# A conv thread that runs over the end of the loop body, and a ternary product with tokens as the stationary operand

**Profiler page.** One profiled execution on the slowest core, in us unless ns is written; L12 is line 12 of the kernel. 1 busy time (PEld: TensorE's weight loads), 2 busy tenths in 40 slices (PEclk: granted clock), 3 DMA queues, 4 the chain that ended last, 5 costly groups with the idle time before them and its releaser, 6 DMA issues.

```text
span 2555.9 us, 54000 instructions
## 1 busy us (share of the span) xinstructions
PE 2275.5 (89%) x21540; PEld 1762.1 (69%) x21540; DVE 1834.8 (72%) x4601; ACT 1445.0 (57%) x3347; POOL 575.6 (23%) x931
## 2 busy tenths in 40 slices
PE   1557999999999999999999999999999999999988
PEld 0345777777777777777777777777777777776756
DVE  5776678767777876876787677777768767767654
ACT  3654655556565555656565565656556555655634
POOL 0111222222122222212222221222223122222202
PEclk9658898998999899898999989998998989999979
DMA  4310000000000000000000000000000000000000
GB/s 161 123 37 10 20 20 11 11 20 20 20 20 20 11 10 20 20 20 20 20 11 11 20 20 20 20 19 11 11 20 20 20 20 19 11 4 9 1 10 10
DMA packets 83114, 57.47 MB, mean 22 GB/s; under 512 B 67888, under 2 KB 67888, under 8 KB 80944
## 3 DMA queue, kind: packets, MB, share of 16 engines
q1 hardware_dynamic: 82864, 54.02, 7.5%
HBM read 35.14 MB, written 18.87 MB: 21 GB/s over the span
## 4 chain that ended last, share of the span: by engine, by line
PE 65%; DVE 23%; ACT 8%; issue 2%; DMA 1%; POOL 0%; SPq 0%; ACTq 0%; DVEq 0%; POOLq 0%
PE banks L500 39%; PE banks L584 3%; PE banks L553 3%; PE banks L568 3%; PE banks L595 3%; PE banks L599 3%; PE banks L511 3%; PE banks L652 2%; PE banks L574 2%; PE banks L545 2%; DVE qT_b L1374 2%; PE banks L520 2%; DVE ln_stats_a L1194 1%; DVE qT_b L1382 1%; ACT work_a L974 1%
## 5 line engine op out<-in xcount | busy, mean ns | idle before, releaser
L500 PE MATMUL banks<-region_b,hi_w 128*128 128x288 f16 x2048 | 400.9, 296 | 0.0
L900 POOL TENSOR_TENSOR region_b<-qT_b,region_b 128x288 f16<-128x288 f32 x256 | 195.5, 770 | 603.7 <-ACT region_b L1117 603.7
L500 PE MATMUL banks<-region_b,lo_w 128*128 128x288 f16 x1024 | 302.6, 296 | 0.0
L500 PE MATMUL banks<-xT_hi_b,hi_w 128*128 128x288 f16 x1024 | 297.9, 291 | 1.0 <-DVE xT_lo_b L1223 1.0
L500 PE MATMUL banks<-xT_lo_b,hi_w 128*128 128x288 f16 x1024 | 297.6, 291 | 0.0
L500 PE MATMUL banks<-xT_hi_b,lo_w 128*128 128x288 f16 x1024 | 297.0, 290 | 0.0
L500 PEld LDWEIGHTS banks<-region_b,hi_w 128*128 128x128 f16 x2048 | 208.1, 103 | 56.8
L1098 ACT ACTIVATE h_steps<-banks,descale 128x288 int16<-128x288 f32 x256 | 127.1, 496 | 139.2 <-PE banks L500 139.2
L1269 DVE TENSOR_REDUCE row_max_b<-banks 72x16 f32<-72x576 f32 x128 | 95.9, 749 | 137.8 <-PE banks L553 133.4
L838 POOL TENSOR_TENSOR work_a<-kvT_a,pair 128x288 f32<-128x288 f32 x128 | 88.8, 699 | 382.0 <-PE banks L584 225.3
L1111 ACT ACTIVATE qT_b<-qT_b 128x288 f32<-128x288 f32 x256 | 111.7, 436 | 105.4 <-DVE qT_b L1374 105.4
(11 more groups left out here) (296 smaller groups left out, 6544.9 us busy)
## 6 DMA issues: line engine op xcount, KB each, us to landing
kvT_a<-conv_out SPq DMA_DIRECT2D x64, 144.0 KB, 3.4
out_tokens<-region_b SPq DMA_DIRECT2D x16, 576.0 KB, 3.7
after_attention_a<-in_x SPq DMA_DIRECT2D x13, 576.0 KB, 3.7
conv_out<-after_attention_a SPq DMA_DIRECT2D x13, 576.0 KB, 2.9
region_b<-in_w SPq DMA_DIRECT2D x6, 1024.0 KB, 4.7
region_b<-in_q SPq DMA_DIRECT2D x2, 1024.0 KB, 5.2
lo_w<-in_o SPq DMA_DIRECT2D x2, 1024.0 KB, 9.3
lo_w<-in_w SPq DMA_DIRECT2D x2, 1024.0 KB, 4.8
```

Source lines behind the costliest of these rows:

```text
L500: r = mm(dst, wp[:, c, cols], xp[:, c, :], start=(c == 0 and k == 0), stop=(c == chunks - 1 and k == 2))
L900: pool.tensor_tensor(al[:, g, :], hs[:, g % FB, :], ah[:, g, :], ALU.subtract).then_inc(al_ok.sem, 1)
```

**Timings so far.**

| What | Value |
|---|---|
| time, median of 3 | 2554.2 us (2553.57 to 2554.92) |
| profiled execution: time, span | 2557.64 us, 2555.9 us |
| TensorE matmul busy | 2275.5 us (89%) |
| VectorE busy | 1834.8 us (72%) |
| ScalarE busy | 1445.0 us (57%) |
| GpSimd busy | 575.6 us (23%) |
| chain that ended last | TensorE 65%, VectorE 23%, ScalarE 8% |

**Computes.**

```python
x = x + _L0_conv_ref(_gn(x), ...)
x = x + _L1_conv_ref(_gn(x), ...)
t = _to_tokens(x)
t = t + _L2_attn_ref(_ln_t(t), ...)      # causal attention, 16 heads
t = t + _L2_ffn_ref(_ln_t(t), weight)    # ternary weights, activations in 8-bit steps
t = t + _L3_attn_ref(_ln_t(t), ...)      # grouped attention, 32 heads on 8
t = t + _L3_ffn_ref(_ln_t(t), W1, W2)    # 512 -> 2048 -> 512, gelu in steps

# _L2_ffn_ref
w_quant = jnp.clip(_ste_round(weight / w_scale), -1.0, 1.0)
a_scale = jnp.clip(jnp.max(jnp.abs(x), axis=-1, keepdims=True), 1e-08, None)
x_quant = jnp.clip(_ste_round(x * (Q_MAX / a_scale)), -Q_MAX, Q_MAX)
y = jnp.einsum('bsi,oi->bso', x_quant, w_quant)
y = y * (w_scale * (a_scale / Q_MAX))
```

**Modification.** The conv thread gets two more steps ahead of each of its two mixing products (`MIX_AFTER` 5 to 7), so it has 45 steps instead of 41. Its steps now come from one sequence over all groups: the first body leaves out its first four, and every later body begins with the last four steps of the conv before; the body after the loop runs the last four. All strings of letters are new. The sync queue stores a group's tokens ahead of the conv's rows. In the ternary layer the tokens become the stationary operand (96 columns loaded, 512 streamed), so that the product comes out with tokens on the partitions; the four evictions by ScalarE and the twelve transposes go, and the weight scale goes into the row scale, one small VectorE instruction.

```diff
-        MIX_AFTER = 5
+        MIX_AFTER = 7
+        LATE_CONV = 4
...
+        def steady_conv(order, early, rest):
+
+            kept = []
+            for which in order:
+                if which == "C":
+                    kept.append("S" if (early if kept.count("S") + kept.count("-") < LATE_CONV else rest) else "-")
+                else:
+                    kept.append(which)
+            return "".join(kept).replace("-", "")
...
+            convs = (None for i in range(3, NG) for _ in conv(i, steady))
             for i in range(NG - 3):
                 begin(f"both{i}", i)
-                run(LOOP[name], A=stage_a(i + 1, True), B=stage_b(i), C=conv(i + 3, steady))
+                run(steady_conv(LOOP[name], i > 0, True), A=stage_a(i + 1, True), B=stage_b(i), S=convs)
             begin("late", NG - 3)
-            run(BOTH[name], A=stage_a(NG - 2, True), B=stage_b(NG - 3))
+            run(steady_conv(LOOP[name], True, False), A=stage_a(NG - 2, True), B=stage_b(NG - 3), S=convs)
...
-                    for o in range(KC):
-                        b = take(i, ("y", 1, o), y_ok[1], o + 1)
+                    for t in range(NT):
+                        b = take(i, ("yT", 1, t), res_ok[1], t + 1)
                         for c in range(KC):
-                            r = mm(banks[:, b, 0:T], tern[:, c, o * P:(o + 1) * P], sa.xh[:, c, :],
+                            r = mm(banks[0:TT, b, 0:C], sa.xh[:, c, t * TT:(t + 1) * TT], tern[:, c, :],
                                    start=(c == 0), stop=(c == KC - 1))
-                        r.then_inc(y_mm[1].sem, 1)
-                    yield
-                    back_to_rows(i, 1)
+                        r.then_inc(yT_mm[1].sem, 1)
+                    yield
                     yield
                     yield from hand_over(rows_in, i, ahead)
...
                     conv_in(i + 3, steady)
+                    store(i)
                     conv_out(i + 3, steady)
-                    store(i)
...
-                    for o in range(KC):
-                        leave_one(i, 1, o, tsc[:, 2:3], None)
...
+                        ch.mark(v.tensor_scalar(amax[:, :], amax[:, :], tsc[0:TT, 2:3], None, ALU.mult))
```

The strings of the loop on TensorE, before and after (the other engines' and the prologue's are new in the same way):

```diff
-                'BBBBABBBABAABABABABABABABABABBABBABABBBAABABABABABABBABBACAA'
-                'BBBBCACABABACABACCBACCCACBCBCCBCCCBBCBACBCBCACCCCBCCCCABAACB'
-                'BCBCBCACBCCBCBCCCCBACBA'),
+                'BBBBABBBCABACABACBABCABABABABABABABBABBABABBBAABABABABABABBA'
+                'CBAABBBBCACABABACABACCBACCCACBCBCCBCCCBBCBACBCBACBCCCCCCACBA'
+                'ABCBCBCBCCABCCBCCBBCACACBCC'),
```

More of the change, by code:

```diff
@@ L321, in build @@
         tok_set = sig("tok_set", NT)
-        ln_chain = {n: sig(f"ln_chain_{n}", 2 + (4 if n == 1 else 0)) for n in ("in", 1, 3)}
+        ln_chain = {n: sig(f"ln_chain_{n}", 2 + (5 if n == 1 else 0)) for n in ("in", 1, 3)}
         var_ok = {n: sig(f"ln_var_ok_{n}") for n in ("in", 1, 3)}
@@ L374, in build @@
         EARLY = (
-            'CCCCCCWCCCCCCCCWCCCCCCWCCCCCCCCWCCCCCWCCCCCCCC')
+            'CCCCCCWCCCCCCCCCCWCCCCCCWCCCCCCCCCWCCCCCCWCCCCCCCC')
         FIRST = {
             'pe': (
-                'WWACAWCCAWCCAWCACCCWCAWCCCACCAWCACACWCWCCCACACWAWCACWACCWCCC'
-                'CCWCWCCACCWACAWAAADADDDCACAADDDDDDAADDDDDADDDADADADDADADDDDD'
-                'DDAADDADDDDADDADDADAAA'),
+                'WWACAWCCAWCCAWCACCCWCCAWCCCCACCAWCACACWCWCCCACACWAWCCACWACCW'
+                'CCCCCCWCWCCACCWACAWAADDDDCCADADDDDDADAADDDDDDDADADDDDADDADDA'
+                'DDADDDADDAADDADDDDAADDADDADAAA'),
             'act': (
-                'WACAWWCCAWCCAWCACCCWCAWCCCACCAWCCACAWCWCCCACACWAWCACWACCWCCC'
-                'CCWCWCCACCWACAWAAADADDDCACAADDDDDDAADDDDDADDDADADADDADADDDDD'
-                'DDAADDADDDDADDADDADAAA'),
+                'WWACAWCCAWCCAWCACCCWCCAWCCCCACCAWCACACWCWCCCACACWAWCCACWACCW'
+                'CCCCCCWCWCCACCWACAWAADDDDCCADADDDDDADAADDDDDDDADADDDDADDADDA'
+                'DDADDDADDAADDADDDDAADDADDADAAA'),
             'dve': (
-                'WACAWWCCAWCCAWCACCCWCAWCCCACCAWCACACWCWCCCACACWAWCACWACCWCCC'
-                'CCWCWCCACCWACAWAAADADDDCACAADDDDDDAADDDDDDDADADADADDADADDDDD'
-                'DDAADDADDDDADDADDADAAA'),
+                'WWACAWCCAWCCAWCACCCWCCAWCCCCACCAWCACACWCWCCCAWCACWACCACWACCW'
+                'CCCCCCWCWCCACCWACAWAADDDDCCADADDDDDADAADDDDDDDADADDDDADDADDA'
+                'DDADDDADDAADDADDDDAADDADDADAAA'),
             'pool': (
-                'WACAWWCCAWCCAWCACCCWCAWCCCACCAWCACACWCWCCCACACWAWCACWACCWCCC'
-                'CCWCWCCACCWACAWAAADADDDCACAADDDDDDAADDDDDADDDADADADDADADDDDD'
-                'DDAADDADDDDADDADDADAAA'),
+                'WWACAWCCAWCCAWCACCCWCCAWCCCCACCAWCACACWCWCCCACACWAAWCACCWCCW'
+                'CCCCCCWACWCCACACWAACWDDADDACCDDADDADADDDDDADDADDDDDDDADDADDA'
+                'DDADDDADDAADDADDDDAADDADDADAAA'),
             'sp': (
-                'WACAWWCCAWCCAWCACCCWCAWCCCACCAWCACACWCWCCCACACWAWCACWACCWCCC'
-                'CCWCWCCACCWACAWAAADADDDCACAADDDDDDAADDDDDADDDADADADDADADDDDD'
-                'DDAADDADDDDADDADDADAAA'),
+                'WWACAWCCAWCCAWCACCCWCCAWCCCCACCAWCACACWCWCCCACACWAWCCACWACCW'
+                'CCCCCCWCWCCACCWACAWAADDDDCCADADDDDDADAADDDDDDDADADDDDADDADDA'
+                'DDADDDADDAADDADDDDAADDADDADAAA'),
         }
@@ L399, in build @@
             'pe': (
-                'BBBBABBBABAABABABABABABABABABBABBABABBBAABABABABABABBABBACAA'
-                'BBBBCACABABACABACCBACCCACBCBCCBCCCBBCBACBCBCACCCCBCCCCABAACB'
-                'BCBCBCACBCCBCBCCCCBACBA'),
+                'BBBBABBBCABACABACBABCABABABABABABBABBABABBBAABABABABABABBABA'
+                'CBAABBBBCACABABACABACCBACCCACBCBCCBCCCBBCBACBCBACBCCCCCCACBA'
+                'ABCBCBCBCCABCCBCCBBCACACBCC'),
             'act': (
-                'BBBBABBBABAABABABABABABABABABBABBABABBBAABABABABABABBABBCAAB'
-                'BABBCCABBACCAABACACCCCCBCACCBCACBBBCBBCABCBCCCACCBCCCCBACAAC'
-                'BCCBBBCACBCBCBCCCCBACBA'),
+                'BBBBABBBABAABACBABCABACBABACBABABBABBABABBBAABABABABABABBABA'
+                'BAABBBBCCACABABACABACCBACCCACBCBCCBCCCBBCBACBCBACBCCCCCCACBC'
+                'ACCACCBBCBCBCCABCCCBCBCBAAB'),
             'dve': (
-                'BBBBABBBABBAABABABABABABABAABBABBABABBBAABABABABABABBBABCAAB'
-                'BBBABCACAABABCAACCCCCBCCACBCCACBCBBBCBACBCBCACBCCBCACACACCBC'
-                'BBBCACCBBCBCCCCBCCACCBA'),
+                'BBBBABBBCABACABACBABCABABABABABABBABBABABAABABBABBABABABBABA'
+                'CBAABBBBCACABABACABACCBACCCACBCBCCBCCCBBCBACBCBACBCCCCCCACBC'
+                'ACCACCBBCBCBCCABCCCBCBCBAAB'),
             'pool': (
-                'BBBBABBBABAABABABABABABABABABBABBABABBBAABABABABABABBABBCAAB'
-                'BABBCCABAABCCAABCACCCCCBCACCBCACBBBCBBCABCBCCCACCBCCCCBACAAC'
-                'BCCBBBCACBCBCBCCCCBACBA'),
+                'BBBBABBBABAABACBACABABCBABCABABABBABBABABBBAABABABABABABBABA'
+                'BAABBBBCCACABABACAACCABCCCABCCCCBCCBCBCACBBCBABCBCCCCACCCBAA'
+                'BCBCBCCBCBACBCCBCBBCACACBCC'),
         }
@@ L422, in run @@
                 next(threads[which])
-            for which in set(order):
+            for which in set(order) - {"S"}:
                 assert next(threads[which], None) is None, which
+        def steady_conv(order, early, rest):
[6 more added lines that the diff above has]
+            return "".join(kept).replace("-", "")
         def conv_name(i):
@@ L454, in turns @@
             begin("loop", 0)
+            convs = (None for i in range(3, NG) for _ in conv(i, steady))
             for i in range(NG - 3):
                 begin(f"both{i}", i)
-                run(LOOP[name], A=stage_a(i + 1, True), B=stage_b(i), C=conv(i + 3, steady))
+                run(steady_conv(LOOP[name], i > 0, True), A=stage_a(i + 1, True), B=stage_b(i), S=convs)
             begin("late", NG - 3)
-            run(BOTH[name], A=stage_a(NG - 2, True), B=stage_b(NG - 3))
+            run(steady_conv(LOOP[name], True, False), A=stage_a(NG - 2, True), B=stage_b(NG - 3), S=convs)
+            assert next(convs, 0) == 0
             begin("tail", NG - 2)
@@ L1214, in layer_norm @@
                         ch.link(dve, i, v.reciprocal(ainv[:, :], amax[:, :]))
+                        if i == 0:
+                            dve.wait_ge(w_scale, 5)
+                        ch.mark(v.tensor_scalar(amax[:, :], amax[:, :], tsc[0:TT, 2:3], None, ALU.mult))
                         ch.link(dve, i, v.tensor_scalar(ainv[:, :], ainv[:, :], 127.0, None, ALU.mult))
```

**Outcome.** New time over old: 1.0088, so slower.

The changed kernel takes 2578.93 us (median), against 2554.75 us for the kernel before on the same chip: the ratio is 1.0088, with a 95% interval from 1.0074 to 1.0102. It is slower by 0.9%. One of its six executions took 4060.4 us, at a granted TensorE clock of 0.819 against 0.912 to 0.915 in the others; the ratio leaves it out.

What follows compares the result with a forecast made beforehand. TensorE sets the loop's time, but VectorE and short chains bound the body's end. Ternary product 13 us, plus 2.7 us x 13 bodies = 35 us, less 12 us, is 36 us: about 2518 us, range 2480 to 2555 us.

Steps and rivals of the forecast that it cites:

- Two more steps between the conv's features and the mixing product take most of the 2.4 us wait away, 2 us a body.: Conv thread: two more steps ahead of the mixing product cut TensorE's 2.4 us wait for GpSimd's features by 2 us a body.
- VectorE and short chains bound the end of the body.: End of the body: VectorE is busy 28.12 of 30 us, so it and short chains between engines bound that stretch.
- The last conv steps run in the next body's projections at no cost.: Last conv steps move into the next body's projections, where TensorE is full and VectorE has slack (20.68 of 30 us).
- 0.7 us of the gaps at the body's end come back, and other waits take 12 us in all.: Moving the last conv steps gives back about 0.7 us of end gaps; filler taken from other waits costs some 12 us.
- The ternary layer gives 13 us, and the 2.4 us wait ahead of it stays.: Ternary product: fewer transposes, evictions and waits save 0.8 us a group, 13 us over 16 groups; the wait ahead stays.
- Slower, if reordered engines meet in new waits of 3 us a body, so 2580 us.: Rival: new waits of 3 us a body between reordered engines, with the ternary product's 13 us, give 2580 us; chance of slower 0.15.
- the other way it named: Within the slower case, chance 0.15: late conv steps hold up the next attention, which needs the conv's buffer.

**Why the prediction was wrong.**

The forecast was 2518 us, faster, with 2480 to 2555 us as the range; measured were 2578.93 us, 0.9% slower than before.

The main cause is the place of the conv's first mixing product in TensorE's new string (the letters that set the order of its work). TensorE comes to it 7.2 us a body before its operand is there, where it was 2.4 us before, and ready steps of the second feed-forward product stand behind it. With that product moved behind three such steps and one set of transposes, on TensorE alone, the same kernel took 2534.4 us, 44.6 us less; its idle time fell by 45.5 us and its busy time stayed, and the operand was as late as before. That is more than the whole loss of 24 us.

- *Two more steps between the conv's features and the mixing product take most of the 2.4 us wait away, 2 us a body.* This is the step that failed. A step in a string is no time: the two steps are letters, and what runs in them on each engine is what the string puts there. The wait grew to 7.2 us. I counted the letters and did not lay TensorE's new string beside those of ScalarE, VectorE and GpSimd, where the squares had gone behind A's normalised rows (2.21 us) and the variance behind the row peak (1.75 us and four small instructions), which made GpSimd start late and then run its reciprocal root, on the way to the operand, in 2.44 + 1.55 us beside VectorE's rounding, where it took 0.69 + 0.20 us before.
- *VectorE and short chains bound the end of the body.* Half right. With the squares and the variance put first, the wait at the mixing product fell to 1.2 us and the time stayed at 2578.2 us, since the other chain then came late, TensorE waited for that, and its ternary products behind the new wait ran in part at the lower clock (69.3 us in all instead of 46.7 us). But VectorE does not set the end whatever TensorE does: with TensorE's own order mended 44.6 us came back.
- *The last conv steps run in the next body's projections at no cost.* Right as far as the rows go: TensorE is busy for 30.00 of 30 us there with them. What this move brings by itself was not measured apart from the strings. Together the new strings and this move brought nothing that shows, even mended: with TensorE's order mended the whole change took 0.9914 of the time before, and the ternary layer alone, with the old orders, 0.9909.
- *0.7 us of the gaps at the body's end come back, and other waits take 12 us in all.* Both terms were mis-sized. At the body's end TensorE's idle time in 30 us did not shrink but grew from 5.46 to 7.23 us, and a wait of 3.4 us a body came up at the first attention's scores, where GpSimd held ready keys behind a layer norm's root; one of 2.0 us for VectorE in the same attention went. Mended alone this one changed little, 2576.8 us, as waits for VectorE and ScalarE took its place.
- *The ternary layer gives 13 us, and the 2.4 us wait ahead of it stays.* The direction held, the size and most of the mechanism did not. Alone, with the old orders, the layer took the kernel to 0.9909 of the time before, 2532.9 against 2558.0 us, so 25 us, and the wait did stay. But some 18 of the 25 us came from a term that my sum does not have: of twelve loop bodies (in one profiled execution of each kernel) seven lasted about 150.0 us before and one with the layer, the others about 147 us either way, and a long and a short body differ in how long TensorE's clock stays at the lower of its two levels (1.2 and 2.4 GHz) behind the first attention's waits. That the layer paid at all is in good part luck. Under the new orders it was worth about 4 us, which the noise does not clear: with the old layer and the new orders the kernel took 2583.2 us, and a body 150.2 us, as with the new layer. There the wait ahead of the ternary product had gone because TensorE had lost its time at the mixing product already. The two parts do not add up: 0.9909 x 1.0105 is 1.0013, and together they gave 1.0088. TensorE's mean granted clock was 0.912 of full speed with both parts and 0.921 with the old layer under the new orders. In one body, behind the wait at the first attention's scores, it was 0.50 for 11.3 us with the new layer (1335.5 to 1346.8 us), and for 10.2 us with the old one (1339.6 to 1349.8 us). So part of the work that the layer saves was given back at a lower clock; why the clock was lower, no run shows.
- *Slower, if reordered engines meet in new waits of 3 us a body, so 2580 us.* This rival, with a chance of 0.15, is what happened, by the waits and not by the other way it named: the next attention was not held up by the conv's buffer, and no such wait of TensorE is in the trace. That its 2580 us came so near is partly luck: it counted 13 us for the ternary layer, which gave about 4 us, and a loss of 3 us a body, where a body grew from 148.7 to 150.2 us in the mean.

**What to carry to other kernels.**

When engines run in a fixed order and the order is changed, read for each product on the critical engine when the engine gets to it and when its operand is there, on all engines; a count of steps says neither. Where a wait shows, first look for ready work behind it on the waiting engine: filling the wait was worth 44.6 us here, and making its operand earlier on the shared engines was worth nothing, as it made another operand late and put other products at the lower clock. Two changes that meet at the same waits have to be measured apart and together: minus 25 us and plus 25 us made plus 24 us.

**What the runs showed of the hardware.**

GpSimd's root over 128x2 elements takes 0.69 us, or 2.44 us when VectorE's rounding passes over 96x512 fp32 elements run beside it (1235.22 to 1237.50 us, the root from 1235.39 to 1237.83 us), and its second step, a multiplication, 0.20 or 1.55 us beside other VectorE instructions. The Trainium skill, page "SBUF — State Buffer", section "Who interferes with whom", says that the two engines share one pair of ports and that a `tensor_scalar` which uses both of VectorE's ports, or an instruction with two inputs in SBUF, can shut GpSimd out until it ends. The trace agrees with it as far as it goes: the root began 0.17 us after the first of six rounding passes and ended 0.33 us after the last, and with the variance moved ahead of the row peak, so that the root no longer lay beside the rounding, it took 0.69 us. These 1.75 + 1.35 = 3.1 us a body were on the path to the mixing product, but with the root back at 0.69 us the time was the same.

The twelve ternary products of one group, with the same operands, took 2.75 us in one kernel and 4.5 us in another (379 and 552 ns for one on average). The difference is TensorE's clock: granted were 1.00 over the products of 2.75 us (1250.65 to 1253.30 us) and 0.59 over a set of 4.5 us (1224.60 to 1228.80 us), that is, the upper of its two levels, and mostly the lower. The latter came behind a wait of TensorE of 2.4 us, the former behind 10 us of matmuls without a gap. Such a wait did not always do it: in the kernel with the conv's squares put first, one group's products took 2.79 us behind a wait of 2.31 us, and another's 4.48 us behind one of 2.17 us.
